# First layers of all routed experts copied to bf16 in DRAM ahead of the gathers (attention and mixture-of-experts layer, eight cores)

## What was changed

A new DRAM tensor `w13_bf` holds the first-layer weights of all 16 experts in bf16. GpSimd's queue fills it by casting DMAs from DRAM to DRAM, four for each expert, each of 128 rows x 2,048 columns: ten experts right behind the loads of `wv` and `woT`, two behind the first shared half, four behind the second. The first weight gather waits for all 64. `gather_hidden` then reads `w13_bf`, without a cast. The second-layer gathers read float32 as before.

```diff
+    w13_bf = nc.dram_tensor("w13_bf", [NE * 128, 8192], BF16, kind="Internal").ap()
...
+        def cast_ahead(x):
+            for q in range(4):
+                e.dma_start(out=w13_bf[x * 128:(x + 1) * 128, q * 2048:(q + 1) * 2048],
+                            in_=W["w13"][x * 128:(x + 1) * 128, q * 2048:(q + 1) * 2048]
+                            ).then_inc(landed("ahead"), 16)
+
...
+        for x in range(0, 10):
+            cast_ahead(x)
         e.wait_ge(*pe.of("pv", 11))
         cast_shared(0)
+        for x in range(10, 12):
+            cast_ahead(x)
         e.wait_ge(*pe.of("pv", NTT - 1))
         cast_shared(1)
+        for x in range(12, NE):
+            cast_ahead(x)
...
-            e.indirect_dma_start(out=W13[lane], out_offset=None, in_=W["w13"],
+            e.indirect_dma_start(out=W13[lane], out_offset=None, in_=w13_bf,
                                  in_offset=bass.IndirectOffsetOnAxis(ap=widx[:, b:b + 1], axis=0),
                                  bounds_check=lim, oob_is_err=False).then_inc(landed(f"w13_{lane}"), 16)
...
         e.wait_ge(*dve.of("widx"))
+        e.wait_ge(landed("ahead"), 64 * NE)
         e.wait_ge(*pe.of("sh3", 0, 3, 3))
         gather_hidden(0)
```

## The computation

```python
# x: [8, 2048, 1024] float32, one sequence for each core
x = x + attention(layernorm(x))          # causal, phi(x) phi(x)^T scores with a distance decay
x = x + moe(layernorm(x))

def moe(xf):                             # E = 16 experts, DFF = 512, TOP_K = 2
    logits = xf @ gate_w.T
    _, topk_idx = top_k(logits + expert_bias, 2)
    ...                                  # gatew[:, e]: normalised sigmoid scores of the two chosen
    for e in range(16):
        h = silu(xf @ w1[e].T + b1[e]) * (xf @ w3[e].T + b3[e])
        y = y + gatew[:, e:e + 1] * (h @ w2[e].T + b2[e])
    hs = silu(xf @ sw1.T + sb1) * (xf @ sw3.T + sb3)      # the shared expert, DFF 1024
    return y + hs @ sw2.T + sb2
```

## Baseline

| profiled execution | |
|---|---|
| its own time | 953.44 us |
| span of its slowest core (core 2) | 951.6 us; the cores lie between 920.9 and 951.6 |
| busy PE, DVE, ACT, POOL | 733.9, 392.2, 247.6, 185.5 us |
| software DMA queue (GpSimd's) | 22720 packets, 89.22 MB, 50.0% of 16 engines' span |
| hardware DMA queues q1 and q10 | 32.73 MB and 14.68 MB, 9.4% and 4.5% |
| HBM read, written | 356.02 MB, 37.22 MB |
| first and last issue of a `gather_hidden` (L408) | 374.1 us, 829.1 us |
| issues of the shared halves (L389) | 262.4 us, 291.5 us |

### One profiled run, no edit

One profiled execution on the slowest core, in us unless ns is written; L12 is line 12 of the kernel. 1 busy time (PEld: TensorE's weight loads), 2 busy tenths in 40 slices (PEclk: granted clock), 3 DMA queues, 4 the chain that ended last, 5 costly groups with the idle time before them and its releaser, 6 DMA issues.

```text
span 951.6 us, 16577 instructions; the slowest of 8 cores (920.9 to 951.6 us)
## 1 busy us (share of the span) xinstructions
PE 733.9 (77%) x6036; PEld 441.8 (46%) x6036; DVE 392.2 (41%) x762; ACT 247.6 (26%) x507; POOL 185.5 (19%) x190
## 2 busy tenths in 40 slices
PE   0567999998999999978755753877597695668894
PEld 0332333344454444457634643755486574653331
DVE  3856543458454762222221311322233132232788
ACT  1567323454524211222211211221132131120000
POOL 0000000000000002132321411433244242113452
PEclk9879999999999999997877967988799798788998
DMA  8860000002166002996999899689938979797997
GB/s 260 219 111 1 1 14 1 1 12 56 40 129 121 2 3 45 176 170 154 189 198 194 152 221 177 145 200 193 195 105 193 213 142 193 176 224 184 281 372 322
DMA packets 37694, 137.68 MB, mean 145 GB/s; under 512 B 13756, under 2 KB 13884, under 8 KB 32624
## 3 DMA queue, kind: packets, MB, share of 16 engines
q0 software_dynamic: 22720, 89.22, 50.0%
q1 hardware_dynamic: 10224, 32.73, 9.4%
q10 hardware_dynamic: 4672, 14.68, 4.5%
HBM read 356.02 MB, written 37.22 MB: 413 GB/s over the span
## 4 chain that ended last, share of the span: by engine, by line
PE 52%; DMA 31%; DVE 8%; issue 5%; ACT 2%; POOL 0%; SPq 0%; DVEq 0%; ACTq 0%; POOLq 0%
DMA warena<-w,hbuf 19%; PE psA L511 8%; PE psB L511 7%; DMA fmA<-w,hbuf 5%; PE psG L511 4%; DMA stage<-L_ffn_sb 3%; PE psH L511 3%; PE psD L511 3%; PE psE L530 2%; PE psC L523 2%; DMA fmA<-y_dr,hbuf 2%; PE psD L524 2%; PE psF L659 2%; PE psH L524 2%; PE psF L523 2%
## 5 line engine op out<-in xcount | busy, mean ns | idle before, releaser
L511 PE MATMUL psA<-hbuf,warena 128*128 128x128 bf16 x512 | 40.1, 251 | 61.0 <-DMA warena<-w,hbuf 59.4
L511 PE MATMUL psB<-hbuf,warena 128*128 128x128 bf16 x992 | 66.1, 228 | 23.4 <-DMA warena<-w,hbuf 22.8
L511 PE MATMUL psG<-hbuf,fmA 128*128 128x128 bf16 x512 | 40.8, 252 | 44.6 <-DMA fmA<-w,hbuf 43.2
L511 PEld LDWEIGHTS psB<-hbuf,warena 128*128 128x128 bf16 x992 | 62.0, 103 | 28.1 <-issue 25.3
L511 PEld LDWEIGHTS psA<-hbuf,warena 128*128 128x128 bf16 x512 | 38.2, 115 | 66.3 <-issue 64.4
L511 PEld LDWEIGHTS psG<-hbuf,fmA 128*128 128x128 bf16 x512 | 38.4, 116 | 49.9 <-issue 47.8
L1419 DVE SCALAR_TENSOR_TENSOR hbuf<-psB,hbuf 128x128 bf16<-128x128 f32 x32 | 9.8, 346 | 119.1 <-PE psB L511 107.8
L402 POOL DMA_INDIRECT stage<-ln_dr,hbuf x24 | 24.1, 1005 | 164.7 <-PE psE L530 104.6
L1419 DVE SCALAR_TENSOR_TENSOR hbuf<-psA,hbuf 128x128 bf16<-128x128 f32 x32 | 9.7, 346 | 107.0 <-PE psA L511 98.2
L530 PE MATMUL psE<-idbf,stage 128*128 128x128 bf16 x304 | 28.2, 244 | 32.0 <-DVE stage L1089 31.3
L389 POOL DMA_DIRECT2D warena<-sw x2 | 1.1, 531 | 253.9 <-PE psE L530 253.9
(11 more groups left out here) (382 smaller groups left out, 1720.7 us busy)
## 6 DMA issues: line engine op xcount, KB each, us to landing
y_dr<-hbuf SPq DMA_DIRECT2D x16, 512.0 KB
y_dr<-pPT SPq DMA_DIRECT2D x16, 512.0 KB
out<-xres ACTq DMA_DIRECT2D x16, 512.0 KB
y_dr<-scr SPq DMA_DIRECT2D x15, 512.0 KB
warena<-sw POOLq DMA_DIRECT2D x3, 2048.0 KB, 18.3
xres<-x_in ACTq DMA_DIRECT2D x4, 1024.0 KB, 15.9
xres<-x_in SPq DMA_DIRECT2D x4, 1024.0 KB, 24.6
warena<-wv POOLq DMA_DIRECT2D x1, 2048.0 KB, 17.3
```

Of the source, the lines that this page charges most:

```text
L511: m = e.matmul(ps, l, r, start=first and i == 0, stop=final and i == n - 1)
```

## Measured

Run time went down by 6.0%.

| | before | after |
|---|---|---|
| median | 954.9 us | 896.59 us (893.22 to 897.55, 4 runs) |
| ratio | | 0.9397, 95% interval 0.9353 to 0.9442 |
| profiled execution, slowest core | core 2, 951.6 us | core 1, 891.6 us |

What follows compares the result with a forecast made beforehand. The prediction took the routed experts' waits for weights, set by bytes read, to bound the kernel from 413 to about 840 us. Sum: 955.7 - 80 (gathers) - 10 (entry) + 5 (copy) = about 870 us, range 838 to 908.

Steps and rivals of the forecast that it cites:

- The gathers: Routed experts' first-layer weight loads: 6.2 us saved on each; the 14 loads behind the first three save about 80 us.
- 10 more at the entry: Entry of the routed stage: first gather goes out later but is short, so the 19.09 us wait shrinks by some 10 us.
- The cost of the copy: Contention in the attention stages and a copy reaching into the routed stage may cost 5 us on the slowest core.
- The start at 315: Copy of the last four experts: starts near 315 us and ends between 375 and 400 us.
- the forecast 200 to 280: GB/s at which the copy was to read; ten experts take 150 to 210 us, done around 215 to 275 us.
- The 19.09 us in the chain: Wait at the first gather, issued at 374 us before the change; claimed to shrink by some 10 us.
- Contention in the attention stages: Copy beside the attention stages, engines idle from 50 to 240 us: part of a 5 us cost on the slowest core.
- The way to a slower kernel: Casts read only some 130 GB/s, shared loads queue behind, copy ends near 580 us: 1030 us; chance of slower 0.04.

## Looking back

### Why the prediction was right in its direction and range, and where it missed

The forecast was 870 us (838 to 908), a gain of 90 us from shorter gathers and 5 us lost to the copy. Measured were 896.59 us, from 954.9. The main cause of the gain is that each first-layer gather reads bf16 and so half the bytes, worth 92 us with no copy beside; a late end of the copy takes 35 of those 92 us back.

- **The gathers: right.** The step was that the bytes read set the time of a load, 18.5 us before and 12.3 us after, for 17 loads, and it gave 80 us, with 10 more at the entry. With bf16 weights that lay in DRAM from the start, no copy at all, the kernel took 862.31 us, a ratio of 0.9032, so the gathers are worth 92 us (86 to 99). In the trace the matrix engine's waits for first-layer weights fall on core 1 from 117.6 to 27.4 us in that kernel, 90 us less, and to 53.2 us in the changed one. The time of a single gather stands in no trace here, so the 6.2 us saved on each are tested only by their sum.
- **The cost of the copy: mis-sized, 35 us and not 5.** This is the step that missed. The prediction let the last four experts' copy start near 315 us and end between 375 and 400, so that the first gather would be late by little and get it back. Those four started at about 346 us, when the second shared half had landed (issued at 291.03 us, 55.0 us to landing), and ended at about 421. The first weight gather went out at 422.06 us in place of about 375, and the third block began at 459.26 us, 34.2 us later than in the kernel without a copy. The tenth was 37.1 us later, the end 35. With the copy and float32 gathers the kernel took 1005.34 us, 5.0% more than before.
- **Why the end was forecast too early.** The rate wasn't at fault: the copy read 2 x 109 = 218 GB/s in 70 to 170 us, and the last four experts 16.8 MB in 75 us, 224 GB/s, both inside the forecast 200 to 280. The addition was. By the prediction's own terms the queue holds, from 262 us on, a shared half (18 us), two experts (30 to 42), the second shared half (18) and four experts (60 to 84), with the first ten experts done only at 276 us at the low rate: that ends at 388 to 438 us. The start at 315 has no room for the second shared half. No row stood behind the 5 us for contention and a late end.
- **What sets the copy's rate.** The prediction priced the copy by the bytes that it reads, at rates seen for loads into SBUF, and the rate came out in the low part of its range. In DRAM the writes count as well: with the engines full, reads plus writes in DRAM came to 327 GB/s for the casting copy, 328 GB/s for the same copy without a cast, and at most 344 GB/s for cast gathers into SBUF. At the end of the kernel before, uncast gathers and stores together moved 302 to 343 GB/s on each core at shares of 0.96 to 1.01. The copy moves 67 + 34 = 101 MB in DRAM, the two shared halves another 8; at 327 GB/s these 109 MB take 333 us, and from 66 us, where the load of `woT` ends, that would end at 399 us. The second layer norm's stores, 4.2 MB, add 13 us to it. Some 9 us up to 421 stay unaccounted for. HBM Reference of the Trainium skill, in Specifications (TRN2), gives about 358 GB/s for each core where both of a pair stream; the 327 to 344 GB/s here are near it if reads and writes are added. A core's own DMA engines can move more: at the end of the kernel before, core 2 moved 413 GB/s in 925 to 935 us, when core 3 was done, and core 6 as much when core 7 was. So what held them to 302 and 314 GB/s in 880 to 910 us is something that two cores share, and the prediction rightly counted the neighbour's traffic among the dangers. That the same holds the copies to 327 GB/s is likely and not shown, as no copy ran with the neighbour idle.
- **Why it isn't caught up.** The tokens' first gathers, issued at 370.91 and 372.25 us, waited as well: the matrix engine got them at 422.02 us, though no wait on the copy stands before them. They use the same queue. DMA: Bandwidth & Descriptors of the Trainium skill says in "Two DMAs through the same engine are not ordered" that the descriptors of one queue of one engine start in order; the trace agrees, with some 50 us from issue to landing. Behind them three weight loads came at once, and the matrix engine waited 8.05, 8.93 and 5.01 us for them. With the 10.41 us for the tokens that is 32.4 of the 34.2 us. It is less than the 47 us by which the first gather was late, as the matrix engine is busy with the shared expert until about 412 us in any case, and the first block began at 413.95 us without a copy. The loss at the entry was then kept: 34.2 us at the third block, 37.1 at the tenth, 35 at the end, in a stage whose DMA engines are busy to 0.83 (436 to 740 us, core 1). That the busy engines are why it can't be caught up is argued, not shown.
- **The 19.09 us in the chain was no idle time.** The prediction took such steps as waits of the matrix engine: 223 us in all, and 10 us to be won at the entry. A step of the chain is the flight of a DMA, and other blocks are computed meanwhile. On core 2, of which that chain is, the first block began at 414.10 us before, and of the first three only the third waited, 6.69 us; all waits for first-layer weights came to 125.4 us. The sum was hardly hurt: the 80 us were made from load times, and with no copy the third block did begin 8.05 us earlier than before (425.07 against 433.12 us on core 1), near the 10 that were forecast, though not out of a 19 us wait.
- **Contention in the attention stages: small, as forecast.** The matrix engine was busy 170.91 us in 50 to 240 us, against 170.25 before, at a DMA share of 1.02 against 0.12. With twelve experts copied beside and nobody reading the copy, the kernel took 857.29, 869.03 and 872.27 us, against 862.31 without a copy: between nothing and some 10 us. In the execution of 869.03 us a shared half landed 34.6 us after its issue, where the kernel without a copy shows 18.0, and the matrix engine waited 5.8 us for it; the changed kernel has no such wait.

The way to a slower kernel that the prediction named, a copy at some 130 GB/s read whose end comes 170 us late, lies on the path on which the loss did arise: with 218 GB/s the first gather was 47 us late, and a copy without a cast, which moves 67 MB in DRAM and not 101, ended at about 382 us and cost nothing that its one run shows (862.55 us, against 862.31 without a copy).

### What to carry to other kernels

Price a DRAM to DRAM copy by what it reads plus what it writes, at the rate at which the profile shows full DMA engines, add every other transfer of its queue in order, and lay its end beside the issue of the first transfer that needs it or shares its queue: here twelve experts' copy, 76 MB of reads and writes that ended before that issue, cost between nothing and some 10 us, and with the tail of all sixteen past it 35 us were lost. Free DMA time in an earlier stage is a budget of bytes, and the last piece to be copied decides.

### What the runs showed of the hardware beyond the expectation

With all 8 cores running, full DMA engines moved 327 GB/s in a cast copy and 328 in an uncast copy, counted as DRAM reads plus DRAM writes, and at most 344 in cast gathers; the cast had no cost of its own that shows. With the neighbouring core done, cores 2 and 6 moved 413 GB/s at the end of the kernel before, where all eight at it had moved 302 to 343 each. The granted clock of the matrix engine rose with fewer waits for weights: on core 1 in 436 to 740 us from 0.86 before, where it was busy 213.23 us, to 0.92 after, where it was busy 241.24 us. Its busy time over the span of core 1 fell from 726.9 to 719.4 us with the same 6,036 matmuls.
